# Softmax division moved from the attention weights to the contexts, once per pair of heads, in seven of eight pairs

## What was changed

In pairs 0 to 6 the exponentials are transposed as they are, without a product. After a pair's eight exponentials VectorE takes all eight reciprocals in one instruction. ScalarE repeats each one 64 times into a free part of Pb (128x512), in slot 10. In slot 0 of the next pair, behind the first scores, TensorE transposes the four tiles of it into psPV, and VectorE multiplies the pair's contexts in ctxT (128x512) by them. What next writes psPV or reads those contexts waits for that product (ctx_scaled). Pair 7 is as before.

```diff
             def transposes(n, u):
-                pe.wait_ge(norm_done, val(n, UNITS, u + 1))
+                if n < PAIRS - 1:
+                    pe.wait_ge(exp_done, val(n, UNITS, u + 1))
+                else:
+                    pe.wait_ge(norm_done, u + 1)
...
+            def spread_rinv(n):
+
+                pe.wait_ge(rinv_repeated, n + 1)
+                pe.wait_ge(ctx_done, val(n + 1, GROUPS, 0))
+                for t in range(OWN):
+                    last = pe.transpose(psPV[:, t * P:(t + 1) * P], Pb[:, 0, HALF + t * P:HALF + (t + 1) * P], identf[:, :])
+                last.then_inc(rinv_spread, 1)
...
# v_transposes, gate_row, late_columns
-                    pe.wait_ge(ctx_done, val(pair, GROUPS, 0))
+                    pe.wait_ge(ctx_scaled, pair)
...
                     if j < UNITS:
                         scores(n, j)
+                    if j == 0 and n:
+                        spread_rinv(n - 1)
...
+            def repeat_rinv(n):
+                act.wait_ge(rinv_done, n + 1)
+                act.wait_ge(tp_done, val(n, CHUNKS, CHUNK0[UNITS - 1]))
+                spread = Pb[:, 0, HALF:S].rearrange("p (t h d) -> p h t d", t=OWN, d=D)
+                act.activation(spread, rinv[:, :].rearrange("p (h t o) -> p h t o", t=OWN, o=1).broadcast_to([P, 2, OWN, D]), ACT.Copy).then_inc(rinv_repeated, 1)
...
+            def invert_all(n):
+                dve.wait_ge(exp_done, val(n, UNITS, UNITS))
+                dve.reciprocal(rinv[:, :], rowsum[:, :]).then_inc(rinv_done, 1)
+
+            def scale_contexts(n):
+                dve.wait_ge(rinv_spread, n + 1)
+                dve.wait_ge(ctx_done, val(n + 1, GROUPS, 0))
+                dve.tensor_tensor(ctxT[:, :, n, :], ctxT[:, :, n, :], psPV[:, :].rearrange("p (t q) -> p t q", q=P),
+                                  ALU.mult).then_inc(ctx_scaled, 1)
...
-                    if 1 <= j < UNITS + 1:
+                    if 1 <= j < UNITS + 1 and n == PAIRS - 1:
                         invert(n, j - 1)
                     if j < UNITS:
                         row_max(n, j)
+                    if j == 0 and n:
+                        scale_contexts(n - 1)
...
-                    if 1 <= j < UNITS + 1:
+                    if 1 <= j < UNITS + 1 and n == PAIRS - 1:
                         normalize(n, j - 1)
                     if 2 <= j < UNITS + 2:
                         pt_lo(n, j - 2)
+                    if j == UNITS and n < PAIRS - 1:
+                        invert_all(n)
```

More of the change, by code:

```diff
@@ L331, in attention_phase @@
             sem("scores_done"), sem("max_done"), sem("exp_done"), sem("norm_done"), sem("rinv_done"))
+        rinv_repeated, rinv_spread, ctx_scaled = sem("rinv_repeated"), sem("rinv_spread"), sem("ctx_scaled")
         tp_done, pthi_done, ptlo_done = sem("tp_done"), sem("pthi_done"), sem("ptlo_done")
@@ L690, in late_columns @@
                 pe.wait_ge(late_acc, (COLUMN_PAIR[n] + 1) * KT)
-                pe.wait_ge(ctx_done, val(n, GROUPS, 0))
+                pe.wait_ge(ctx_scaled, n)
                 for t in range(KT):
@@ L800, in exps @@
                 act.wait_ge(max_done, val(n, UNITS, u + 1))
+                if n and u == 0:
+                    act.wait_ge(rinv_done, n)
+                if n and u == 2:
+                    act.wait_ge(rinv_spread, n)
                 if u >= 2 or n:
@@ L869, in context_hi @@
                 act.wait_ge(z_done, z_count(PAIRS - 1, V0 if i in (2, 3) else 1))
-                act.wait_ge(ctx_done, val(PAIRS - 1, GROUPS, 0 if i < OWN else GROUPS - 1 + (i - OWN)))
+                if i < OWN:
+                    act.wait_ge(ctx_scaled, PAIRS - 1)
+                else:
+                    act.wait_ge(ctx_done, val(PAIRS - 1, GROUPS, GROUPS - 1 + (i - OWN)))
                 act.activation(c_hi[:, tiles, pairs, :], ctxT[:, tiles, pairs, :], ACT.Copy).then_inc(chi_done, 1)
@@ L941, in _ @@
                         v_hi(n, j // 2)
+                    if j == SLOTS - 1 and n < PAIRS - 1:
+                        repeat_rinv(n)
                     if j == GROUP_SLOTS[-1]:
@@ L992, in normalize @@
                 width = key_tiles(u) * P
-                dve.wait_ge(rinv_done, val(n, UNITS, u + 1))
+                dve.wait_ge(rinv_done, PAIRS - 1 + u + 1)
                 dve.tensor_scalar(Pb[:, u % 2, 0:width], Pb[:, u % 2, 0:width], rinv[:, u:u + 1], None, ALU.mult
```

## What the kernel has to compute

```python
h = _layernorm(x) * (1 + ca) + sa
q, k, v = (split_heads(h @ W.T) for W in (Wq, Wk, Wv))      # 16 heads of 64
scores = where(causal, einsum('bhqd,bhkd->bhqk', q, k), -inf)
attn = softmax(scores / sqrt(64))
ctx = einsum('bhqk,bhkd->bhqd', attn, v)
x = x + ga * (ctx @ Wo.T + bo)
h = _layernorm(x) * (1 + cb) + sb
x = x + gb * (h @ W.T + b + lora(h))                        # 8 experts, top 2, rank 16
```

## Where the time went without the edit

| | before |
|---|---|
| time, median of 3 | 530.24 us (529.76 to 531.21) |
| profiled execution | 529.25 us, span 527.5 us |
| TensorE busy (PE) | 481.1 us, 91% |
| VectorE busy (DVE) | 399.0 us, 76% |
| ScalarE busy (ACT) | 265.2 us, 50% |
| GpSimd busy (POOL) | 107.6 us, 20% |
| transposes of Pb, line 578 | 320 in 47.2 us |
| product with the reciprocal, line 994 | 64 in 61.9 us |
| low part of the transposes, line 1002 | 96 in 54.3 us |

### One profiled run, no edit

The page is one execution under the profiler, slowest core; times in us unless marked ns, Lnnn a source line. Parts: engine busy times, 40 slices in busy tenths (PEclk is TensorE's granted clock), DMA queues, the critical chain, the costliest instruction groups (busy, mean ns, idle before and its releaser), DMA issues. The chain is left out here.

```text
span 527.5 us, 7301 instructions; the slowest of 8 cores (525.8 to 527.5 us)
## 1 busy us (share of the span) xinstructions
PE 481.1 (91%) x2613; PEld 409.2 (78%) x2613; DVE 399.0 (76%) x778; ACT 265.2 (50%) x490; POOL 107.6 (20%) x60
## 2 busy tenths in 40 slices
PE   0499999999999999999997999999998999999994
PEld 0477787888778878887885888888775877889994
DVE  4898769669848876975789498586988778994853
ACT  1397556647545645664673375454459327333110
POOL 1097303013011110301210111110009800001110
PEclk9999999999999999999999999999998999999998
DMA  8999435224430602433146337113926241001011
GB/s 231 337 335 289 125 79 160 80 81 95 145 81 26 181 33 82 120 120 100 55 128 165 116 83 236 41 40 109 273 98 220 67 115 41 1 1 41 40 42 40
DMA packets 16148, 61.33 MB, mean 116 GB/s; under 512 B 2160, under 2 KB 2544, under 8 KB 15088
## 3 DMA queue, kind: packets, MB, share of 16 engines
q1 hardware_dynamic: 16112, 60.87, 38.2%
HBM read 54.57 MB, written 2.10 MB: 107 GB/s over the span
## 5 line engine op out<-in xcount | busy, mean ns | idle before, releaser
L610 PE MATMUL psX<-hT_hi,W_hi 128*128 128x512 f32 x280 | 113.5, 406 | 0.0
L610 PE MATMUL psX<-hT_lo,W_hi 128*128 128x512 f32 x280 | 110.1, 393 | 0.0
L610 PE MATMUL psX<-hT_hi,W_lo 128*128 128x512 f32 x280 | 109.9, 393 | 0.0
L508 POOL TENSOR_TENSOR W_lo<-W_in,W_hi 128x1024 fp32r<-128x1024 f32 x21 | 50.9, 2427 | 252.0 <-ACT W_hi L893 252.0
L817 ACT ACTIVATE PT_hi<-psT 128x512 fp32r<-128x512 f32 (+1 forms) x96 | 47.2, 527 | 54.4 <-PE psT L578 54.1
L994 DVE TENSOR_SCALAR Pb<-Pb,rinv 128x256 f32<-128x256 f32 (+1 forms) x64 | 61.9, 966 | 0.3
L610 PEld LDWEIGHTS psX<-hT_hi,W_lo 128*128 128x128 f32 x280 | 52.6, 188 | 11.0
L610 PEld LDWEIGHTS psX<-hT_lo,W_hi 128*128 128x128 f32 x280 | 52.8, 189 | 8.9
L610 PEld LDWEIGHTS psX<-hT_hi,W_hi 128*128 128x128 f32 x280 | 52.8, 188 | 8.9
L1002 DVE TENSOR_TENSOR PT_lo<-psT,PT_hi 128x512 fp32r<-128x512 f32 (+1 forms) x96 | 54.3, 592 | 3.5 <-ACT PT_hi L817 3.3
L594 PE MATMUL psPV<-PT_hi,Vs 128*128 128x256 f32 x192 | 47.3, 284 | 5.6 <-DVE PT_lo L1002 3.9
(11 more groups left out here) (260 smaller groups left out, 978.8 us busy)
## 6 DMA issues: line engine op xcount, KB each, us to landing
late_w<-in_wlate SPq DMA_DIRECT2D x32, 512.0 KB, 5.5
W_in<-in_wqkv SPq DMA_DIRECT2D x23, 512.0 KB, 4.7
early_w<-in_wearly SPq DMA_DIRECT2D x16, 512.0 KB, 13.3
Ww_in<-in_w SPq DMA_DIRECT2D x4, 1160.0 KB, 9.9
xn<-in_x SPq DMA_DIRECT2D x8, 512.0 KB, 10.1
Qx<-Qs SPq DMA_DIRECT2D x16, 256.0 KB, 3.8
Wo_in<-in_wo SPq DMA_DIRECT2D x4, 1024.0 KB, 11.6
xt<-in_x SPq DMA_DIRECT2D x4, 512.0 KB, 6.6
```

Of the source, the lines that this page charges most:

```text
L508: pool.tensor_tensor(out=W[1][:, part, :, :], in0=W_in[:, n % 2, :, :], in1=W[0][:, part, :, :].bitcast(F32), op=ALU.subtract).then_inc(w_ ...
L610: last = pe.matmul(out, weight, moving, start=i == 0, stop=i == ZMM - 1)
```

## Timing with the edit

The kernel now needs 1.0% more time.

| | before | changed |
|---|---|---|
| time, median | 530.0 us (6 runs, 529.01 to 531.21) | 535.37 us (6 runs, 533.51 to 537.69) |
| ratio to before | | 1.010, 95% interval 1.0068 to 1.0132 |
| span of the profiled execution | 527.5 us (cores 525.8 to 527.5) | 535.9 us (cores 528.5 to 535.9) |
| TensorE busy, slowest core | 481.1 us | 488.8 us |
| VectorE busy, slowest core | 399.0 us | 364.3 us |

A forecast was written before the change was run, and what follows sets the result against it. The prediction took TensorE to bound the pair loop. Its terms summed as 530.2 - 6.5 + 3.5 + 3.4 = 530.6, stated as 530.8 us, no change, with a range of 527.6 to 533.8 us.

The forecast's parts named there:

- TensorE bounds the pair loop: Pair loop: TensorE busy 47.46 and 44.96 of 48 us, VectorE about 36; only TensorE's waits or added work move the end.
- The gain: Pair loop: 6.5 us from fewer TensorE waits; four added transposes in each of seven pairs cost 3.5 us in all.
- the waits for PT_lo: TensorE waits 4.2 us ahead of the transposes and 3.0 us ahead of the contexts because normalisations let VectorE fall behind.
- The waits in slot 0: Gate rows (pairs 2, 4) and late columns (5, 7): psPV comes free later, TensorE stands about 0.85 us, 3.4 us more.
- the step that priced a wait at its own length: At gate rows and late columns, TensorE's standing of about 0.85 us each was added to the time as 3.4 us.
- the forecast's own terms: Whole kernel: 6.5 us gained, 3.5 us for added transposes and 3.4 us of standing lost.

## Looking back

### Why the prediction was wrong

**The main cause.** The change makes the transposes of the reciprocals and the product on VectorE share the one PSUM bank psPV with what TensorE writes next in slot 0, the first of a pair's eleven slots, in four pairs: a gate row (two matmuls of 512 columns) in pairs 2 and 4, the late columns (16 matmuls of one column) in pairs 5 and 7. The waits for that product were 0.87 us at each of the two gate rows and 0.87 and 2.37 us at the two late columns, and at the late columns the granted clock fell to half, on six of eight cores in pair 5 and on all eight in pair 7. With the late columns alone put into a free bank (the unused half of psA) the changed kernel took 527.96 us instead of 535.37 us, 0.21% faster than the kernel before instead of 1% slower; with the gate rows moved as well, 524.04 us.

**That TensorE bounds the pair loop** was right: 35 us less of VectorE's work did not shorten the kernel by itself.

**The gain, forecast as 6.5 us less 3.5 us for the added transposes, 3.0 us net**, was right in size, in part by luck. With the waits in slot 0 removed from both kernels, the part from pair 0 to the end took 369.0 us without and 365.3 us with the division by pair, 3.7 us. The forecast took the gain from the waits for PT_lo, and these fell by only 4.0 us (9.4 to 5.4). Timing TensorE from each start to the next in the traces of these two kernels (core 5 of the one without, core 1 of the one with the division by pair) shows the rest: the 28 added transposes took 2.7 us, all waits of TensorE together fell by 4.4 us, and the 320 transposes of the weights followed one another more closely, 34.1 us instead of 36.2 us, in gaps too short for the list of waits. That is 6.5 us gained and 2.7 us added; why the transposes run closer was not tested.

**The waits in slot 0, forecast as 0.85 us each, 3.4 us in all,** were 5.0 us. Three were as forecast (0.87 us each). The fourth, in pair 7, was 2.37 us: the forecast took the row maximum, which VectorE does ahead of the product, to start as the scores end. It does so in pair 5: on core 5 it started 0.4 us before TensorE began to stand (290.66 us, against 291.94 less 0.87 us). In pair 7 VectorE is still at products for the output weights, and it started 1.2 us after TensorE had begun to stand (388.39 us, against 389.56 less 2.37 us). The old trace showed the same queue (its row maximum started at 388.17 us on core 5, behind the same products), without harm, because TensorE did not wait for it then.

**What failed outright is the step that priced a wait at its own length.** Where the clock stayed up, the changed kernel would have needed about 372.3 us from pair 0 to the end (its medians for the first four stretches, 50.8 and 43.8 us of cores 0 and 1, 50.85 us of core 1, and 46.4 us as with the late columns moved). That is 1.8 us more than before, close to the forecast's own terms with 5.0 us of waits in place of 3.4 us (6.5 gained, 3.5 and 5.0 lost: 2.0 us more). It needed 376.7 us: 4.4 us went to matmuls at the lower clock. That a wait alone does this was shown in the kernel before, unchanged but that its late columns waited for the pair's first row maximum: TensorE stood 3.1 us longer, the part from pair 0 to the end became 5.4 us longer (cores 4 to 7 of one profile), and the clock fell at the same two places.

The granted clock was 1.00 ahead of these places and 0.50 behind (core 5: up to 294.20 and from 294.30 us on, up to 389.75 and from 389.90 us on), and the rows at the lower level show matmuls 0.42 to 0.43 us apart against 0.23 us, which is 1.2 in place of 2.4 GHz. What TensorE did before the fall in pair 5 was four transposes, 0.87 us of nothing and the 16 matmuls of one column; on two of the six cores it fell while these ran, on the other four within the next 1.4 us. In pair 7 it was four transposes and 2.37 us of nothing; on six of eight cores the clock fell during the 16 matmuls, on one just before them and on one behind them. The Trainium skill, page "TensorE: Matmul & The Clock Gate", section "Part 1: The HAM clock gate (the "warmup" mystery)", names these two levels, the lower one after idleness. The trace agrees on both levels, and there was idle time before each fall, though as little as 0.87 us in pair 5. Idle time of 0.87 us alone did not do it: the waits at the gate rows left the clock up on all eight cores. Nor did the transposes and the 16 matmuls alone: with no wait in between they left it up in both pairs on all eight cores. Since cores 0 and 1 had the same 0.87 us wait in pair 5 and no dip there, the wait makes a dip likely and not certain; the time of the kernel, that of the slowest of eight cores, takes nearly the worst of the eight draws (the part from pair 0 to the end took 376.7 us on the median core and 380.1 us on the slowest, where another wait of 1.6 us came on top).

### What to carry to other kernels

When a step of work is inserted in front of a shared PSUM bank, list everything that writes the bank next, and read for each place where the engine that must finish stands in its own queue then; one mean value for all places hides the worst. Price a wait of a busy TensorE at more than its length where one-column matmuls stand beside it: here two waits ahead of 16 of them each, 3.1 us together, cost 5.4 us, while 0.87 us ahead of two wide matmuls brought no fall of the clock. And look for a free bank before giving up a change: here it turned a loss of 1% into a gain of 1%.

### What the runs showed of the hardware that I had not expected

- A dip of the clock is nearly free where TensorE would have waited anyway: in the kernel before, the four cores with a dip at 280 us took 50.1 to 50.2 us over that pair and the four without 50.1 us. The same holds for a short dip at 401 us: four cores that had it took 46.8 us from pair 7 to the end, as did the two without, but on core 0, where it lasted from 400.4 to 407.2 us, it was 48.4 us.
- VectorE lost part of its relief to GpSimd. In the changed kernel, eleven of the 26 late sums of core 2 (two SBUF inputs) started while a GpSimd subtraction ran, and took 1.49 to 2.68 us; the others took 1.23 to 1.29 us. The GpSimd timeline of core 2, then VectorE's:

```profile
220.67 2.39 POOL L509 TENSOR_TENSOR W_lo<-W_in,W_hi 128x1024 fp32r<-128x1024 f32 x1 [6.83 <-ACT W_hi L920]
```

```profile
221.49 2.67 DVE L1085 SCALAR_TENSOR_TENSOR mod_acc<-late_w,c_silu,mod_acc 128x1024 f32<-128x1024 f32 x1
...
247.31 1.27 DVE L1085 SCALAR_TENSOR_TENSOR mod_acc<-late_w,c_silu,mod_acc 128x1024 f32<-128x1024 f32 x1
```

  The sum that starts at 221.49 us ends 1.1 us after the subtraction does (223.06 us); the one at 247.31 us, with GpSimd idle, takes 1.27 us. Their mean rose from 1318 to 1616 ns. In the kernel before (core 1), only three of the 26 started under a subtraction, 1.65 to 1.66 us each; there 17 of the 64 products with the weights did (333 to 2871 ns each over all 64). PT_lo, with one input in PSUM, kept its mean (592 and 598 ns). The Trainium skill, page "GPSIMD Engine Reference", section "1. Specifications", says that GpSimd's SBUF interfaces are shared with VectorE instructions that have two SBUF inputs or run in a 2-port mode; by that rule, the trace agrees for the sums. On core 2 it reached TensorE once: a low part of Ks took 2.89 us under a subtraction, and the scores of pair 5 waited 1.63 us. No run isolated this.
